# One exponential over both score banks of a half unit, in place of one for each bank

**Trace summary.** How to read it: one execution, slowest core, us unless ns; L and a number is a source line. 1 busy time by engine, 2 the same in 40 slices (tenths; PEclk the granted TensorE clock), 3 DMA queues, 4 the chain that set the end, 5 groups by cost and what they waited for, 6 DMA issues and landing times.

```text
span 1090.7 us, 20667 instructions
## 1 busy us (share of the span) xinstructions
PE 922.5 (85%) x7233; PEld 450.4 (41%) x7233; DVE 860.7 (79%) x1812; ACT 700.2 (64%) x1354; POOL 610.1 (56%) x747
## 2 busy tenths in 40 slices
PE   1799999999999999824999987789899999999871
PEld 0222323232323233213888765345454454445361
DVE  5788888888888897443777988779888989678875
ACT  1278887778787877712777763466676667657534
POOL 1424263758585644553215475758778776645646
PEclk9999999899999999965999997789998999989985
DMA  7464462636272712402778774224134123120002
GB/s 207 104 178 137 145 166 107 163 129 184 109 211 103 228 70 109 151 20 80 232 236 273 227 239 114 79 38 102 48 55 101 44 60 82 39 45 3 2 1 77
DMA packets 86927, 128.14 MB, mean 117 GB/s; under 512 B 12324, under 2 KB 59684, under 8 KB 85796
## 3 DMA queue, kind: packets, MB, share of 16 engines
q1 hardware_dynamic: 82728, 118.42, 37.4%
q0 software_dynamic: 4096, 8.40, 2.7%
HBM read 64.13 MB, written 62.13 MB: 116 GB/s over the span
## 4 chain that ended last, share of the span: by engine, by line
PE 31%; DVE 14%; POOL 5%; issue 2%; ACT 1%; DMA 1%; SPq 1%; POOLq 0%; DVEq 0%; ACTq 0%
PE PS L576 5%; PE PV L522 5%; DVE MX L766 4%; PE PS L1254 3%; PE PS L1256 3%; PE PS L1255 3%; DVE stat L250 2%; PE PS L538 2%; PE PM L468 1%; DVE YM L290 1%; PE PV L1265 1%; PE PS L552 1%; DVE HL L1377 1%; PE PV L1295 1%; PE PM L510 1%
## 5 line engine op out<-in xcount | busy, mean ns | idle before, releaser
L766 DVE TENSOR_REDUCE MX<-PS 128x2 f32<-128x1024 f32 (+2 forms) x448 | 505.5, 1139 | 114.1 <-PE PS L576 55.2
L699 ACT ACTIVATE arena<-PS 128x512 f32<-128x512 f32 (+1 forms) x896 | 459.4, 566 | 155.8 <-PE PS L542 66.8
L576 PE MATMUL PS<-ops 48*128 48x512 bf16 (+3 forms) x1024 | 293.1, 362 | 33.0 <-DVE MX L766 16.1
L522 PE MATMUL PV<-arena,VO 128*32 128x512 f32 (+3 forms) x2048 | 241.8, 545 | 1.2 <-ACT arena L699 1.2
L542 PE MATMUL PS<-ops 50*128 50x512 bf16 x512 | 168.8, 392 | 15.8 <-ACT arena L699 8.9
L576 PEld LDWEIGHTS PS<-ops 48*128 48x128 bf16 x1024 | 72.3, 96 | 233.4 <-issue 159.9
L538 PE MATMUL PS<-ops 50*128 50x512 bf16 (+1 forms) x384 | 124.4, 369 | 11.7 <-DMA ops<-MT 8.8
L271 POOL TENSOR_TENSOR ve<-mv,eps 128x4 f32<-128x4 f32 x47 | 11.7, 248 | 148.4 <-DVE mv L259 148.2
L1377 DVE TENSOR_TENSOR HL<-H,HH 128x512 fp32r<-128x512 f32 x92 | 70.4, 765 | 22.1 <-ACT HH L1321 20.5
L1354 POOL TENSOR_TENSOR ZL<-ZF,ZH 128x512 fp32r<-128x512 f32 x23 | 30.2, 1312 | 87.1 <-ACT ZH L1335 83.3
L1130 POOL DMA_INDIRECT grouped_rows<-ZB,SLOT x64 | 63.2, 987 | 19.5 <-issue 18.0
(11 more groups left out here) (189 smaller groups left out, 1752.5 us busy)
## 6 DMA issues: line engine op xcount, KB each, us to landing
WB<-expert_weights SPq DMA_DIRECT2D x46, 512.0 KB, 5.0
grouped_rows<-RT SPq DMA_DIRECT2D x80, 256.0 KB, 2.8
ops<-scratch_q SPq DMA_DIRECT2D x64, 192.0 KB, 5.0
expert_weights<-WST SPq DMA_DIRECT2D x8, 1024.0 KB, 7.4
scratch_q<-SPL SPq DMA_DIRECT2D x16, 384.0 KB, 2.6
ops<-scratch_k SPq DMA_DIRECT2D x32, 192.0 KB, 4.0
ZTK<-grouped_rows SPq DMA_DIRECT2D x23, 256.0 KB, 4.2
grouped_rows<-YOUT SPq DMA_DIRECT2D x23, 256.0 KB, 4.3
```

Source lines behind the costliest of these rows:

```text
L522: m = pe.matmul(PV[32 * j:32 * j + 32, q0(t):T], VO[:, b % 2, t, kv, :], P[:, u % 4, j, q0(t):T], start=(t == 0), stop=(t == NT - 1))
L576: m = pe.matmul(bank[:, at:at + keys(i)], QO[r, b % 2, h // 2, i * 128:(i + 1) * 128], KO[r, b % 2, keys_at(h), 0:keys(i)], start=at == 0, ...
L699: nc.scalar.activation(dst, src, ACT.Exp).then_inc(S["p_ready"], 1)
L766: nc.vector.tensor_reduce(mx, src, AX.X, ALU.max).then_inc(S["a_free"], 1)
```

**Timings so far.**

| | us |
|---|---|
| median of 3 runs | 1088.04 |
| lowest, highest | 1082.94, 1092.26 |
| the profiled execution's own time | 1092.49 |
| its span | 1090.7 |
| TensorE matmul busy | 922.5 (85%) |
| VectorE busy | 860.7 (79%) |
| ScalarE busy | 700.2 (64%) |
| GpSimd busy | 610.1 (56%) |
| exponentials (L699), 896 | 459.4 |

**Task.**

```python
x = x + LN(attn0(LN(x)))      # x: 8 x 512 x 128, 16 heads of 8, full attention
x = x + LN(moe(LN(x)))        # 8 experts, top 2 of 8, hidden 512, gelu
x = x + LN(attn1(LN(x)))      # 16 query heads, 4 key groups, rope, causal
x = x + LN(channel_mix(LN(x)))

def attn0(x):                 # attn1 alike, with a causal mask
    dot = jnp.einsum('bthd,bshd->bhts', q, kk)
    att = jax.nn.softmax(dot, axis=-1)
    out = jnp.einsum('bhts,bshd->bthd', att, v).reshape(b, t, k)
    return jnp.einsum('btk,ok->bto', out, Wu) + bu
```

**Modification.** ScalarE waits until both banks of the turn are full and issues one activation over the two banks (1024 columns, or 512 in the narrow causal turns), which adds 2 to `p_ready`. What it computes is the same, and the order of TensorE's instructions and its waits stay as they are.

```diff
-                            for j in (1, 0):
-                                act.wait_ge(S["b_full"], 2 * turn(b, u, half) + 2 - j)
-                                if causal:
-                                    first, last = span(t, half)
-                                    dst = P[:, u % 4, :, first:last].rearrange("p (k j) n -> p j k n", j=2)[:, j]
-                                    src = ONE_B[j][:, 0:2 * (last - first)].rearrange("p (k n) -> p k n", k=2)
-                                else:
-                                    dst, src = P[:, u % 4, 2 * half + j, :], ONE_B[j][:, :]
-                                nc.scalar.activation(dst, src, ACT.Exp).then_inc(S["p_ready"], 1)
+                            act.wait_ge(S["b_full"], 2 * turn(b, u, half) + 2)
+                            both = PB[1].rearrange("p (j x) -> p j x", j=2)
+                            if causal:
+                                first, last = span(t, half)
+                                dst = P[:, u % 4, :, first:last].rearrange("p (k j) n -> p j k n", j=2)
+                                src = both[:, :, 0:2 * (last - first)].rearrange("p j (k n) -> p j k n", k=2)
+                            else:
+                                dst, src = P[:, u % 4, 2 * half:2 * half + 2, :], both
+                            nc.scalar.activation(dst, src, ACT.Exp).then_inc(S["p_ready"], 2)
```

**Predicted.** The prediction took the serial chain of a turn (fill both banks, handover, exponential, handover) to bound both attentions: 1088 us before + 50 first attention + 48 causal attention = 1186 us, range 1140 to 1220.

**Outcome.** Run time went up by 9.2%.

The changed kernel takes 1186.95 us (median; 1185.54 to 1199.25) against 1089.67 us before, a ratio of 1.092 with a 95% interval of 1.088 to 1.096: slower by 97 us.

The account below looks back on a forecast made before the run.

Parts of the forecast that it names:

- The main cause: Score banks in both attentions: filling and exponentials no longer overlap, so a turn becomes fill both, hand over, exponential, hand over.
- The saving by the wide instruction: ScalarE's exponential: 1.04 us for one pass over 1024 columns against 1.08 us for two of 512, saving only 0.04.
- The first attention: Turn of 1.63 us grows to 1.82 to 1.85 us (floor 1.76), times 256 turns: +50 us (floor +33).
- The causal attention: Longer turns, about 1.5 us by group of six turns, times 32: +48 us.
- full-width first half: Causal attention: a turn of 2.14 us against 1.92 before.
- full-width second half: Causal attention: a turn should lose about 0.6 us.
- short turn: Causal attention: about 1.28 us where fill and exponentials overlapped before, an estimated loss of 0.5 us.
- The rival: TensorE's work between turns already hides the wait and ScalarE's smaller work shortens evictions: near 1075 us; faster by over 1%: 0.03.

**Why the prediction was right, and where its stages were mis-sized.**

The prediction said 1186 us (1140 to 1220), as 1088 us and +50 us in the first attention and +48 us in the causal one. Measured: 1186.95 us, made of +69 and +24 us in the stages (and +2 between them). That the total was so close is luck: the two errors cancelled.

**The main cause, right.** A turn fills two banks with scores and exponentiates them. Before, ScalarE exponentiated one bank while TensorE filled the other. The one exponential over both starts when the second bank is full and gives both back when all 1024 columns are read, so filling and exponentials take turns, and a turn of the first attention grew from 1.61 to 1.88 us. This was shown by leaving the instructions as they were and changing only their waits: with two exponentials of 512 columns that both start late and both release late the kernel took 1217.6 us against 1092.2 us, a loss of 125 us, of which up to 31 us (an estimate) went to a lower TensorE clock; the change itself lost 97. The late start alone cost 29 us (1121.0), the late release alone 35 us (1127.4): either leaves one bank in overlap. Moving the two matmuls that the exponential waits for next to each other brought the changed kernel from 1187.0 to 1156.4 us; the same move gained nothing in the kernel before (1088.2 against 1090.0).

**The saving by the wide instruction, right in being small.** The prediction took 1.04 us for 1024 columns, against 1.08 us for two of 512 back to back. The trace after has 1.023 us. The exponentials of the whole program fell from 459.4 to 430.9 us busy, 28.5 / 448 = 0.06 us a turn. Forms of the two instructions, after (the second row is that of the narrow causal turns; count, busy us, mean ns):

```profile
L699 ACT ACTIVATE arena<-PS 128x1024 f32<-128x1024 f32 x384 | 392.7, 1023 | 233.6 <-PE PS L542 161.2 <-PE PS L552 61.7 <-PE PS L538 10.1
...
L699 ACT ACTIVATE arena<-PS 128x512 f32<-128x512 f32 x64 | 38.2, 597 | 52.0 <-PE PS L552 28.6 <-PE PS L538 23.5
```

(1023 - 597) / 512 = 0.83 ns a column and 171 ns fixed; of these, two in a row already hide 2 x 0.597 - 1.09 = 0.10 us (before the change, two of 512 columns ran back to back in 1.08 to 1.09 us). So one instruction less saves some 0.07 us, not 0.17. The Trainium skill, "ScalarE: Activation LUTs", section "What ACT_TABLE_LOAD costs", states 186 ns + 0.833 ns a column for an activation with immediate scale and bias, and an overlap of about 93 ns between two in a row; this trace agrees on the column and the overlap (0.83 ns, 0.10 us), and its fixed part is 15 ns smaller (171 ns).

**The first attention, mis-sized: +69 us, not +50.** The step that failed is the size of what comes on top of the chain. Its sum was 0.60 to fill both banks + 1.04 for the exponential + two handovers of 0.06 (from the end of an exponential to the waiting matmul, and back) = 1.76 us, with a turn taken at 1.82 to 1.85 for delays. An undisturbed turn took 1.82 us (1.02 + 0.06 to the next matmul + 0.74 from there to the next exponential), so the fill with its handover was 0.74, not 0.66; and the average turn took 1.88 us. The base was mis-sized too: 1.63 us a turn from a window of 250 us, 412.3 / 256 = 1.61 us over the stage. 0.27 us by 256 turns is 69 us. What TensorE's weight loads waited for in the first attention, before and then after (total us, times, longest):

```profile
PEld PS L542 <- ACT arena L699: 57.3, 141, 1.7
PEld PV L522 <- issue: 36.4, 127, 0.5
PEld PS L576 <- DVE MX L766: 23.4, 36, 1.7
```

```profile
PEld PS L542 <- ACT arena L699: 97.9, 177, 2.0
PEld PV L522 <- issue: 53.8, 127, 0.8
...
PEld PS L576 <- DVE MX L766: 7.2, 7, 1.7
```

The wait for exponentials grows; the wait for VectorE's maxima shrinks. VectorE is not what sets the longer turn: after the change it is busy for 351 of the stage's 481 us and waits longer for TensorE's maxima scores, 104.4 us there against 44.3 before.

**The causal attention, mis-sized: +24 us, not +48.** The failed step is the one that took a turn's growth, read from one window, as the stage's: 1.5 us a group of six turns, where the stage grew by 24.3 / 32 = 0.76 us. The 1.5 is not the sum of its terms either. It gave 0.22 us to a full-width first half, 0.6 to the full-width second half and 0.5 to a short turn; a group has three, one and two of these, together 2.3 us, or 72 us over the stage. Measured from the first exponential of each turn to that of the next, mean of the 32 groups (us):

| from turn | 1, wide | 2, wide | 3, wide | 4, short | 5, wide | 6, short |
|---|---|---|---|---|---|---|
| before | 1.46 | 1.84 | 1.77 | 1.20 | 2.03 | 2.50 |
| changed | 1.82 | 2.02 | 1.76 | 1.67 | 1.98 | 2.31 |
| difference | +0.36 | +0.18 | -0.01 | +0.47 | -0.05 | -0.19 |

Half of the intervals pay for the lost overlap; in the other half something else had filled the time before. The same waits in this stage, before and after:

```profile
PEld PS L576 <- DVE MX L766: 28.8, 40, 2.4
PEld PS L538 <- ACT arena L699: 17.6, 41, 1.6
...
PEld PS L538 <- DMA ops<-MT: 11.5, 9, 2.3
```

```profile
PEld PS L538 <- ACT arena L699: 60.4, 118, 2.7
...
PEld PS L576 <- DVE MX L766: 20.8, 45, 1.7
...
PEld PS L538 <- DMA ops<-MT: 1.1, 1, 1.1
```

The wait for exponentials grew by 42.8 us, close to what was forecast; but 8.0 us of waiting for maxima and 10.4 us for the load of the maxima rows (`ops<-MT`) disappeared into it, which leaves 24.4 us. That these sums meet the stage's +24.3 so closely, and that 42.8 is near the +48 forecast, is partly luck, since waits can overlap; the granted clock of the stage was also higher, 0.96 against 0.93. No run separated the two in this stage.

**The rival, wrong.** The other way named was that TensorE's value matmuls already space the banks far enough apart, which would have ended near 1075 us. They come once a unit, after its first turn, and the wait for exponentials rose in both attentions.

**What to carry to other kernels.**

Before merging two instructions that each empty one of two buffers, write down the chain of a turn as it will be: release, fill of both, handover, the merged instruction, handover. Where that is longer than the present turn, the merge costs the difference at every turn, and the fixed cost saved (here 0.06 us a turn against 0.27 us lost) can't pay for it; another pair of buffers might avoid that, which no run tested. When waits are added to a stage, subtract from the new wait those of other engines that end inside it, and look at what the producer's order puts ahead of the instructions waited for: here two matmuls moved together gave back 31 us.

**What the runs showed of the hardware.**

- The losses of starting late (29 us) and releasing late (35 us) are not additive: together 125 us, or some 94 us without what the lower clock took (an estimate).
- Swapping two matmuls shortened the way from the first awaited matmul to the exponential from 0.74 to 0.52 us. Matmuls on different row groups (rows from 0 and rows from 64 of the array) run side by side: the awaited pair takes 0.39 us, as one of them does. The Trainium skill, "TensorEngine Tiling (Array Packing)", section "Key Properties", states that different tiles can execute weight loads and matmuls in parallel; this pair agrees. On the same group they run one after the other, some 0.23 us apart (322.40 to 322.63 in the changed kernel). The pair starts together in both orders, at 322.40 in the changed kernel and at 320.13 after the swap. But in the changed kernel the maxima scores that stand between the two in TensorE's order end at 322.63 + 0.38 = 323.01, and the exponential starts 0.13 us later; after the swap it starts 0.13 us after the pair's own end at 320.52. So it looks as if a matmul counts as done only after the ones ahead of it in the order; that is read from these rows, and no run tested it alone.
- With the exponentials both starting and releasing late, TensorE's granted clock over the first attention was 0.88, where the changed kernel, with nearly the same waits, had 0.99. In one stretch of 10 us it fell to 0.73 and in the next to 0.59. It was at full speed until 434.6 us; TensorE had been busy for 7.39 of the 10 us before that and had stood idle for 1.29 us, waiting for exponentials, shortly before the fall. The changed kernel kept 1.00 from 410 to 420 us with 7.20 us busy. So a kernel with more waits may pay for them a second time; what decides it was not settled.
